# Eight probability tiles instead of four in the third layer of an attention block, with a new order within its step

**Trace summary.** The page is one execution under the profiler, slowest core; times in us unless marked ns, Lnnn a source line. Parts: engine busy times, 40 slices in busy tenths (PEclk is TensorE's granted clock), DMA queues, the critical chain, the costliest instruction groups (busy, mean ns, idle before and its releaser), DMA issues.

```text
span 2691.0 us, 62132 instructions
## 1 busy us (share of the span) xinstructions
PE 2520.9 (94%) x18696; PEld 1978.5 (74%) x18696; DVE 2057.7 (76%) x4792; ACT 1306.3 (49%) x2826; POOL 1074.7 (40%) x1173
## 2 busy tenths in 40 slices
PE   5999999999999489999999995999999999999998
PEld 3788888888887366666666663777777777777775
DVE  6788788888885188888888884777777777777775
ACT  2444444454444134444444442566566666566564
POOL 4354454554543456555555530222323222323222
PEclk7999999999999799999999997999999999999998
DMA  5655545555452267666666662444544444444441
GB/s 159 172 146 139 155 137 151 145 139 160 136 151 67 76 201 212 197 204 187 194 192 187 188 183 71 119 137 122 135 125 122 121 136 124 136 127 121 123 128 55
DMA packets 266444, 388.91 MB, mean 145 GB/s; under 512 B 76456, under 2 KB 226624, under 8 KB 254080
## 3 DMA queue, kind: packets, MB, share of 16 engines
q1 hardware_dynamic: 231952, 296.70, 38.9%
q0 software_dynamic: 28672, 86.28, 11.5%
q10 hardware_dynamic: 5744, 4.98, 0.6%
HBM read 218.51 MB, written 166.20 MB: 143 GB/s over the span
## 4 chain that ended last, share of the span: by engine, by line
PE 86%; issue 4%; DVE 4%; ACT 3%; POOL 2%; DMA 1%; SPq 0%; ACTq 0%; DVEq 0%; POOLq 0%
PE dense L1437 25%; PE score L1437 22%; PE work L1437 18%; PE o_ps L1437 11%; PE work L1449 3%; PE work L1673 2%; PE work L1585 2%; PE dense L1673 1%; DVE by_layer L1129 1%; DVE top L1084 1%; ACT probs L783 1%; ACT att_t L800 1%; ACT att_n L815 1%; ACT shift_t L805 1%; PE dense L1449 0%
## 5 line engine op out<-in xcount | busy, mean ns | idle before, releaser
L1084 DVE TENSOR_REDUCE top<-score 128x4 f32<-128x480 f32 (+1 forms) x1024 | 664.8, 671 | 249.6 <-PE score L1437 242.2
L783 ACT ACTIVATE probs<-score 128x512 f32<-128x512 f32 (+1 forms) x768 | 436.9, 596 | 285.2 <-PE score L1437 198.9
L1437 PE MATMUL dense<-parts_w,turned_parts 128*128 128x512 f32 (+1 forms) x1920 | 497.1, 379 | 0.0
L1437 PE MATMUL score<-k_stack,q_stack 96*128 96x240 f32 (+1 forms) x1536 | 481.6, 390 | 8.9 <-DMA k_stack<-k_d 4.8
L1437 PE MATMUL score<-q_stack,k_stack 100*120 100x256 f32 (+1 forms) x2048 | 443.4, 315 | 6.4 <-DVE top L1084 2.0
L1437 PEld LDWEIGHTS score<-q_stack,k_stack 100*120 100x120 f32 (+1 forms) x2048 | 330.0, 187 | 82.7 <-issue 30.7
L1437 PEld LDWEIGHTS dense<-parts_w,turned_parts 128*128 128x128 f32 x1920 | 317.1, 190 | 50.3 <-issue 13.2
L1437 PEld LDWEIGHTS score<-k_stack,q_stack 96*128 96x128 f32 x1536 | 293.8, 196 | 76.1 <-issue 29.2
L1437 PE MATMUL dense<-turned_parts,parts_w 128*128 128x256 f32 x2304 | 310.1, 287 | 7.7 <-POOL turned_parts L542 7.7
L1437 PEld LDWEIGHTS dense<-turned_parts,parts_w 128*128 128x128 f32 x2304 | 287.0, 191 | 8.5 <-POOL turned_parts L542 8.5
L624 POOL TENSOR_TENSOR rstd<-var_eps,neg_half 128x2 f32<-128x2 f32 x96 | 83.3, 867 | 360.7 <-DVE var_eps L1047 360.7
(11 more groups left out here) (154 smaller groups left out, 4490.9 us busy)
## 6 DMA issues: line engine op xcount, KB each, us to landing
q_d<-qhl SPq DMA_DIRECT2D x288, 256.0 KB, 3.4
q_stack<-q_d SPq DMA_DIRECT2D x96, 768.0 KB, 5.7
k_d<-khl SPq DMA_DIRECT2D x96, 256.0 KB, 2.5
k_stack<-k_d SPq DMA_DIRECT2D x64, 384.0 KB, 7.9
k_d<-khl SPq DMA_DIRECT2D x192, 120.0 KB, 3.8
k_stack<-k_d SPq DMA_DIRECT2D x128, 180.0 KB, 6.0
x_d<-y SPq DMA_DIRECT2D x64, 256.0 KB, 2.2
x_in<-x_d POOLq DMA_DIRECT2D x64, 256.0 KB, 5.4
```

Source lines behind the costliest of these rows:

```text
L783: act.activation(at, score[0:KQ[L], u % 2, :], ACT.Exp, scale=SCALE).then_inc(probs_ready.sem, 1)
L1084: dve.tensor_reduce(top[:, t, heads * j:heads * (j + 1)], score[:, u % 2, 0:heads * keys].rearrange("p (h k) -> p h k", h=heads), AX.X, AL ...
L1437: return pe.matmul(dst, lhs, rhs, start=start, stop=stop, skip_group_check=True)
```

**Timings so far.**

| | kernel before |
|---|---|
| time, median of 3 runs | 2685.8 us |
| profiled execution's own time | 2692.68 us |
| its span | 2691.0 us |
| PE / DVE / ACT / POOL busy, whole span | 94% / 76% / 49% / 40% |
| third layer, 1700 to 2600 us: PE / DVE / ACT / POOL busy | 898.78 / 705.43 / 544.94 / 259.42 us of 900 |
| granted TensorE clock in that stretch | 1.00 |

**Reference program.**

```python
def _L1_ffn_ref(x, W_qkv, b_qkv, W_gate, b_gate, W_experts, b_experts):
    B, S, D = x.shape          # 32, 256, 256; H = 16, hd = 16, E = 8, TOP_K = 2
    qkv = (x @ W_qkv + b_qkv).reshape(B, S, 3, H, hd)
    q, k, v = (qkv[:, :, 0], qkv[:, :, 1], qkv[:, :, 2])
    attn = jnp.einsum('bqhd,bkhd->bhqk', q, k) / jnp.sqrt(jnp.asarray(hd, x.dtype))
    attn = jax.nn.softmax(attn, axis=-1)
    attn_out = jnp.einsum('bhqk,bkhd->bqhd', attn, v).reshape(B, S, D)
    gate = jax.nn.softmax(x @ W_gate + b_gate, axis=-1)
    top_g, top_i = jax.lax.top_k(gate, TOP_K)
    combine = jnp.sum(jax.nn.one_hot(top_i, E, dtype=x.dtype) * top_g[..., None], axis=2)
    expert_out = jnp.einsum('bsd,edf->bsef', x, W_experts) + b_experts
    moe_out = jnp.einsum('bsef,bse->bsf', expert_out, combine)
    return attn_out + moe_out
...
x = x + jnp.tanh(g_ffn[1]) * _L1_ffn_ref(_layernorm(x, axis=-1), ...)
```

**Modification.** The third layer gets eight probability tiles: four as before and four in the memory of `wq0`, `wk0`, `wv0` and `wo0`, which only the first layer reads. Its exponential of tile `u` waits for the product of tile `u - 8`. The order of the work within a step of the third layer is changed on TensorE, ScalarE, VectorE and the queue that issues some of the loads. On TensorE, the groups of adjacent `products` in a step go from [6], [8, 10], [12, 14], [0], [2, 4] to [6], [8, 10, 12, 14], [0, 2, 4]. No instruction is added or removed; the first two layers keep their tiles and order. Left out of the diff below are the same renaming in the other users of the tiles, and in the queue of loads, where the load of the next rows moves ahead of the first experts' sums and the load of the residual behind the last.

```diff
@@ -112,7 +112,9 @@
         tg = sb("tg", [P, 4])
         first_w = ["wq0", "wk0", "wv0", "wo0"]
         later_w = ["uo_f", "wq1", "wk1", "wv1", "wo1"]
-        w = {n: sb("w_" + n, [P, KT, D]) for n in first_w + later_w}
+        first_mats = sb("first_mats", [P, len(first_w), KT * D])
+        w = {n: first_mats[:, i].rearrange("p (k d) -> p k d", k=KT) for i, n in enumerate(first_w)}
+        w.update({n: sb("w_" + n, [P, KT, D]) for n in later_w})
         col0 = ["bq0", "bk0", "bf", "bi", "bc", "in_c"]
         col1 = ["bq1", "bk1", "bq2", "bk2"]
         col = {n: sb("col_" + n, [P, KT]) for n in col0 + col1}
@@ -176,8 +178,13 @@
         top2 = sb("top2", [P, QT, H])
         shift_hl = sb("shift_hl", [P, QT, 2 * H], F32R)
         shift_t = sb("shift_t", [P, 2, S], F32R)
-        NPR = 4
-        probs = sb("probs", [P, NPR, 2 * S])
+        NPR = [4, 4, 8]
+        probs = sb("probs", [P, NPR[0], 2 * S])
+
+        def prob_tile(L, u):
+
+            i = u % NPR[L]
+            return probs[:, i, :] if i < NPR[0] else first_mats[:, i - NPR[0], :]
         att_t = sb("att_t", [P, 4, S])
         rec = sb("rec", [P, QT, H])
         att = sb("att", [P, QT, D])
...
@@ -769,17 +776,17 @@
                 act.activation(hx[:], dense[:, 0, :], ACT.Copy).then_inc(hx_ready.sem, 1)
             def exponential(L, m, u):
-                at = probs[0:KQ[L], u % NPR, :]
+                at = prob_tile(L, u)[0:KQ[L], :]
                 if L == 0:
                     act.wait_ge(clipped.sem, clipped.at(0, m, u + 1))
                     act.activation(at, at, ACT.Exp, scale=SCALE).then_inc(probs_ready.sem, 1)
                     return
                 act.wait_ge(scores_made.sem, scores_made.at(L, m, u + 1))
-                if u >= NPR:
-
-                    act.wait_ge(pv_made.sem, pv_made.at(L, m, u - NPR + 1))
+                if u >= NPR[L]:
+
+                    act.wait_ge(pv_made.sem, pv_made.at(L, m, u - NPR[L] + 1))
                 else:
-                    act.wait_ge(pv_made.sem, pv_made.at(L, m - 1, NU[L] + u - NPR + 1))
+                    act.wait_ge(pv_made.sem, pv_made.at(L, m - 1, NU[L] + u - NPR[L] + 1))
                 act.activation(at, score[0:KQ[L], u % 2, :], ACT.Exp, scale=SCALE).then_inc(probs_ready.sem, 1)
             def rows_turned(L, n):
@@ -937,43 +944,41 @@
                     exponential(2, l, 9)
                     exponential(2, l, 10)
                     exponential(2, l, 11)
-                if n is not None:
-                    high(2, n, k_made, kh_ready, khl, 0, "bk", S)
-                if l is not None:
                     exponential(2, l, 12)
                     exponential(2, l, 13)
                     exponential(2, l, 14)
                     exponential(2, l, 15)
+                if n is not None:
+                    high(2, n, k_made, kh_ready, khl, 0, "bk", S)
                 if m is not None:
                     expert(slot, m, 0, 1)
+                    expert(slot, m, 1, 0)
+                if l is not None:
+                    attended_half(2, l, 1)
+                if m is not None:
                     shift_half_turned(2, m, 0)
                     move_half(2, slot, m, 0)
-                if l is not None:
-                    attended_half(2, l, 1)
-                if m is not None:
-                    expert(slot, m, 1, 0)
                     expert(slot, m, 1, 1)
                     exponential(2, m, 0)
                     exponential(2, m, 1)
+                if n is not None:
+                    gate_exponential(n)
+                if m is not None:
                     exponential(2, m, 2)
-                if n is not None:
-                    gate_exponential(n)
-                if m is not None:
                     exponential(2, m, 3)
+                    expert(slot, m, 2, 1)
                     exponential(2, m, 4)
+                    shift_half_turned(2, m, 1)
                     exponential(2, m, 5)
-                    expert(slot, m, 2, 1)
                     exponential(2, m, 6)
-                    shift_half_turned(2, m, 1)
+                    move_half(2, slot, m, 1)
+                if n is not None:
+                    combined_turned(n)
+                if m is not None:
                     exponential(2, m, 7)
-                if n is not None:
-                    combined_turned(n)
-                if m is not None:
-                    move_half(2, slot, m, 1)
+                    expert(slot, m, 3, 1)
                 if n is not None:
                     bias_turned(n)
-                if m is not None:
-                    expert(slot, m, 3, 1)
             def body(L, slot, m, n, l, r, p):
                 (first_layer, second_layer, third_layer)[L](slot, m, n, l, r, p)
...
@@ -1355,10 +1360,10 @@
                     maximum(2, m, 0)
                     maximum(2, m, 1)
                     maximum(2, m, 2)
+                if n is not None:
+                    rows_low(1 - slot, n)
+                if m is not None:
                     maximum(2, m, 3)
-                if n is not None:
-                    rows_low(1 - slot, n)
-                if m is not None:
                     maximum(2, m, 4)
                     maximum(2, m, 5)
                     maximum(2, m, 6)
@@ -1369,13 +1374,13 @@
                     shift_half(2, m, 0)
                 if p is not None:
                     stats_of(2, p)
-                if n is not None:
-                    keys_low(2, n)
-                if p is not None:
                     normalised(2, p)
                 if m is not None:
                     maximum(2, m, 8)
                     maximum(2, m, 9)
+                if n is not None:
+                    keys_low(2, n)
+                if m is not None:
                     maximum(2, m, 10)
                     maximum(2, m, 11)
                     maximum(2, m, 12)
@@ -1385,11 +1390,10 @@
                 if m is not None:
                     maximum(2, m, 14)
                     maximum(2, m, 15)
+                if l is not None:
+                    attended(2, l, tiles=(1,))
                 if n is not None:
                     logits(n)
-                if l is not None:
-                    attended(2, l, tiles=(1,))
-                if n is not None:
                     values(2, 1 - slot, n)
                 if m is not None:
                     expert(slot, m, 2)
...
@@ -1882,64 +1886,63 @@
             def third_layer(slot, m, n, l, r, p):
                 if m is not None:
                     tops(2, slot, m, 0, l)
+                if n is not None:
+                    turn_rows(2, n)
+                if m is not None:
                     tops(2, slot, m, 1, l)
                     expert(slot, m, l, 0, 0)
                     tops(2, slot, m, 2, l)
-                if n is not None:
-                    turn_rows(2, n)
+                if l is not None:
+                    products(2, 1 - slot, l, 6)
                 if m is not None:
                     tops(2, slot, m, 3, l)
                     expert(slot, m, l, 0, 1)
                     tops(2, slot, m, 4, l)
-                if l is not None:
-                    products(2, 1 - slot, l, 6)
+                if n is not None:
+                    queries_half(n, 1 - slot, 0)
                 if m is not None:
                     tops(2, slot, m, 5, l)
                 if n is not None:
-                    queries_half(n, 1 - slot, 0)
+                    queries_half(n, 1 - slot, 1)
                 if m is not None:
                     tops(2, slot, m, 6, l)
-                if n is not None:
-                    queries_half(n, 1 - slot, 1)
-                if m is not None:
                     tops(2, slot, m, 7, l)
+                    expert(slot, m, l, 1, 0)
+                if l is not None:
+                    second(2, 1 - slot, l, 8, m)
                 if n is not None:
                     keys_half(n, 1 - slot, 0)
                 if l is not None:
-                    second(2, 1 - slot, l, 8, m)
                     second(2, 1 - slot, l, 9, m)
+                    second(2, 1 - slot, l, 10, m)
                 if n is not None:
                     keys_half(n, 1 - slot, 1)
                 if l is not None:
-                    second(2, 1 - slot, l, 10, m)
-                if m is not None:
-                    expert(slot, m, l, 1, 0)
-                if l is not None:
                     second(2, 1 - slot, l, 11, m)
                 if m is not None:
                     shift_half(2, m, n, l, 0)
                 if l is not None:
                     second(2, 1 - slot, l, 12, m)
+                if m is not None:
+                    expert(slot, m, l, 1, 1)
+                if l is not None:
+                    second(2, 1 - slot, l, 13, m)
+                    second(2, 1 - slot, l, 14, m)
+                if m is not None:
+                    expert(slot, m, l, 2, 0)
```

(109 more changed lines are left out.)

**Forecast.** TensorE was taken to bound the third layer. From 2685.8 us, 21 us for fewer product groups and 4 us for other stalls were taken off, the other two layers keeping 1650 us: 2661 us, range 2646 to 2682.

**Outcome.** Change in run time: -0.88%.

The changed kernel took 2665.8 us (median of 5 runs, 2664.42 to 2673.36). Its ratio to the kernel before is 0.9912, with a 95% interval of 0.9887 to 0.9938, so it is faster by 0.9%. The ratio is that of the means of five runs of each kernel (the kernel before: 2685.15 to 2697.85 us); against the median of 2685.8 us the difference is 20.0 us. The profiled execution has a span of 2663.9 us against 2691.0 us. The share of busy TensorE is unchanged at 94%.

The account below looks back on a forecast made before the run.

Parts of the forecast that it names:

- TensorE sets the pace: Third layer: TensorE busy 898.78 of 900 us, and the chain of a 31.01 us step is TensorE alone.
- Waits of ScalarE for products are slack: Third layer: ScalarE's 62.9 us of waiting for products is slack, and freeing it is by itself worth little.
- The price of a group: Third layer's step: each products group costs 0.19 + 0.14 us; two fewer save 0.66 us per step, 21 us over 32 steps.
- Other stalls: Third layer's steps: some 0.4 us each, as when score tiles wait for banks; new spacing removes perhaps a third, 4 us.
- The way to the other side: Third layer: tighter score runs and the later keys' split add 0.3 us of waits at three places per step, giving 2690 us.

**Why the prediction was right.**

The forecast was 2661 us, and the kernel took 2665.8 us. The saving was put at 25 us; it is 20 us between the medians and, by the ratio of 0.9912, 24 us. The main cause is in the third layer's 30-odd steps, in each of which TensorE goes into and out of the products three times and no longer five: its step fell from 31.12 to 30.38 us. With two of the groups split again, and no other change, the step was back at 31.00 us and the kernel at 0.9986 of the time before.

- **TensorE sets the pace.** This held. It was busy for 898.78 of 900 us before and 898.95 after, and from 1700 to 2570 us its chain has, in either kernel, nothing beside TensorE's own pieces but a gap of 0.1 us in every second step. Short waits hide in the pieces, as below.
- **Waits of ScalarE for products are slack.** This held, and was run: with eight tiles and nothing else the waits of 62.9 us vanished and the kernel took 0.9995 of the time before. The memory is worth nothing by itself. It allows products to be put off until more of them can be done in one go: with four tiles the gathered order could not run at all, since the exponential of tile 12 would wait for a product that stands behind scores which wait for that exponential.
- **The price of a group.** It was put at 0.33 us, of which 0.14 fixed and 0.19 behind the products, read from 8 matmuls in 0.57 us, 16 in 1.00, and a pair of scores in 0.43 rather than 0.24 behind products. For two groups that made 0.66 us per step. Two readings bear on it. With both groups split again in the changed kernel the step grew by 0.62 us. And between the kernels before and after, the fixed parts fell by about 0.27 us and what stood behind products by 0.40, 0.67 together. The term was sized rightly. With only one of the groups split again the step grew by 0.23 us; there the group cost 0.33 as well, and a wait of 0.11 us for a maximum went away with it. The Trainium skill, in "TensorEngine Tiling (Array Packing)", section "Key Properties", says that changing the tiling mode drains TensorE. The trace fits this but shows only the cost, not a drain: the products are 128*32 matmuls among ones of 128 columns, and the score tile behind them takes 0.43 us instead of 0.23. The products also differ from the scores in data type, f32 against fp32r. Against that as the cause speaks that the transposes are f32 too, at 128*128, and leave the score tile behind them at its usual 0.23, as in this chain of the changed kernel; but products of another shape or type were not run, so it stays open.

```profile
2029.16 0.23 PE score L1441
2029.40 0.44 PE dense L1677 x4
2029.84 0.23 PE score L1441
```

- **Other stalls, 4 us over the layer**, or 0.12 us per step, a third of an estimate. The size came out: in the new order with the two groups split again, so with five groups as before, the step took 31.00 us against 31.12. Of these 0.12 us, 0.07 are one wait that is gone, that of the products behind the ninth row-wise tile for the last exponential (1.07 us for sixteen matmuls, and 1.00 elsewhere). Where the rest comes from was not found, and the share of a third was a guess that came true.
- **The way to the other side** was that tighter runs of shifted scores and the later rounding of the keys would bring 0.3 us of waits at three places. The mechanism is real and its sign for the keys was read wrongly. The gathered products do not pay unless the rounding moves behind the exponentials: with it moved back to where it had been, on ScalarE and VectorE alone, TensorE waited 0.49 us for an exponential at one score tile and the step was 31.10 us, the whole gain lost. Gathering the products and leaving every other order alone gave 31.19 us a step and 0.9997 of the time. Waits of that kind do take back everything, and the new order is there to avoid them. Beyond the groups the forecast credited that order with 4 us; in truth the gain from the groups hangs on it too. The sum held because the changed kernel had the right order already. The prediction named these waits and gave no reason why they would stay away, so that they did was in part luck.
- **What makes the gain possible.** Four moves next to the gathered products are enough together: the keys rounded behind the exponentials and not among them, one expert chunk between two shifted scores, one row-wise score tile ahead of the products, and one expert chunk ahead of that tile. With all but the last, the step stood at 31.00 us; with the last, at 30.43, and the kernel at 0.9923 of the time before. Until the last wait was removed, each repair only moved it: from one exponential, to a maximum, to another exponential. The Trainium skill, in "TensorE: Matmul & The Clock Gate", section "Architectural detail: the array is 16× 32×32, not 1× 128×128", says that ScalarE and VectorE take their instructions strictly in order. The trace agrees: with the keys rounded among the exponentials, the scores that TensorE's wait hung on were made by 2023.12 us, but their exponential began only at 2023.89, behind the key rounding ahead of it in ScalarE's list, which took from 2023.18 to 2024.01 and overlapped it by its last 0.12 us.

**What to carry to other kernels.**

Count how often the busiest engine changes between kinds of matmul in a step, read the price of one change from a short piece behind the odd kind, and look for buffers that allow fewer changes; the buffers themselves bring nothing. Whatever is taken out from between two tiles that share a pair of banks was also their spacing: put other work of the busiest engine of about the length of one eviction in its place (here a chunk of 0.70 us against an exponential of 0.61), and take side work out of the evicting engine's list there. When one repair shows no gain, look at the chain again before giving up the idea, for the wait may have moved by one tile; here almost all of the gain came with the last of four repairs.

**What the runs showed of the hardware.**

A group of column-tiled products (128*32, f32) costs a fixed part: 8 matmuls take 0.57 us, 16 take 1.00, 24 take 1.43 and 32 take 1.86, that is 0.43 for each eight and 0.14 for the group. The first score tiles behind a group take 0.19 to 0.20 us longer; four transposes of 128*128 f32 leave no such trace, the tile behind them takes 0.23. Where two groups of sixteen replaced one of 32, with one score tile between, both parts were seen at once: 2.00 us for 1.86, and 0.86 us for 0.67 on two tiles. Unexpected was how little share of busy time tells here: in the changed kernel with the key rounding moved back among the exponentials, ScalarE was busy for 60% of the stretch, and 0.83 us of its work in the wrong place cost TensorE 0.7 us in every step, while TensorE showed as 98% busy (883.98 of 900 us).
